# Zero-tile products in the prologue of a fused adapter, attention and expert kernel, with constant rows folded and every engine's order changed

## What was changed

22 products of the zero tile are added to TensorE's order ahead of the first scores: 12 before any other product, then 1, 2, 1, 1, 2 and 3 between the later ones. The style network's products move from the prologue to behind the first scores, and the mask products come earlier (masks(0) right behind the embedding's products). The value bias is added where the turned context is copied. The output bias rows bo and b2 become two more rows of the bf16 bias table (PARTS 72 to 74 rows), so the fp32 rows, the pair product that made them and the whole of output_start go: the feed-forward now adds onto the sum that attended() left in the bank. The style scales move from VectorE to GpSimd, two routing tiles move to PSUM, ScalarE loads a table set once more, and the orders of all four engines are changed. The diff is cut: imports of constants, part of the VectorE order and the host's packing are left out.

```diff
 # constants and tables
+ROWS = E + 2
+PARTS = 64 + ROWS
...
-    ("sty_w2", 2 * D), ("pick", E), ("b1_rep", 128), ("b2_rep", D), ("row_pair", D), ("ones", S))
+    ("sty_w2", 2 * D), ("pick", ROWS), ("b1_rep", 128), ("rows_rep", D))
...
+        def rank(b):
+            return P[5 + b][:, 408:408 + E]
+        def lead(b):
+            return P[5 + b][:, 0:E * E].rearrange("p (e f) -> p e f", e=E)
...
 # GpSimd
+            def style_scales():
+                pool.wait_ge(p_style, 2)
+                pool.wait_ge(p_soft, 3)
+                pool.tensor_tensor(gain[:, :], soft[:, 1, :], soft[:, 3, :], ALU.add).then_inc(p_gain, 1)
+                pool.wait_ge(p_gain, 1)
+                pool.tensor_scalar(style_n[:, :], gain[:, :], IN_EPS, -1.0, ALU.add, ALU.mult).then_inc(p_gg, 1)
+                pool.tensor_scalar(style_g[:, :], gain[:, :], IN_EPS, vec("ln_g"), ALU.add, ALU.mult).then_inc(p_gg, 1)
...
+            inverse_root(0, 0)
             masked()
-            inverse_root(0, 0)
             inverse_root(1, 0)
             inverse_root(0, 1)
-            biases()
             inverse_root(1, 1)
             weights1_low(0)
+            weights2_low(0)
+            biases()
+            weights2_low(1)
             weights1_low(1)
-            weights2_low(0)
             weights1_low(2)
+            weights2_low(2)
+            style_scales()
             weights1_low(3)
+            weights2_low(3)
+            inverse_root(2, 0)
+            weights2_low(4)
             weights1_low(4)
-            inverse_root(2, 0)
             weights1_low(5)
-            weights2_low(1)
+            weights2_low(5)
+            weights1_low(6)
             inverse_root(3, 0)
-            weights1_low(6)
-            weights2_low(2)
+            weights1_low(7)
+            weights2_low(6)
             inverse_root(4, 0)
-            weights1_low(7)
+            weights2_low(7)
             inverse_root(2, 1)
             hidden_low(0)
-            weights2_low(3)
             hidden_low(2)
             inverse_root(3, 1)
-            weights2_low(4)
+            hidden_low(4)
             inverse_root(4, 1)
-            hidden_low(4)
             hidden_low(6)
-            weights2_low(5)
-            weights2_low(6)
-            weights2_low(7)
             hidden_low(8)
...
 # ScalarE
-                act.activation(rows_sb[:, :], PAIR, ACT.Copy).then_inc(p_style, 1)
...
-                act.activation(ctxT[:, b, :], CTX_TURNED, ACT.Copy).then_inc(s_ctxT, 1)
+                act.activation(ctxT[:, b, :], CTX_TURNED, ACT.Identity, bias=vec("bv")).then_inc(s_ctxT, 1)
...
             sines()
-            time_sines()
-            subject_out()
-            time_silu()
             tables("gelu_and_others")
             adapter_hidden(0)
-            style_first_out()
             adapter_hidden(1)
+            tables("silu_and_others")
+            time_sines()
+            time_silu()
             tables("natural_log_exp_and_others")
+            subject_out()
             queries(0, 0)
+            values(0)
             queries(0, 1)
-            style_second_out()
             queries(0, 2)
             queries(0, 3)
-            values(0)
             exps(0)
-            style_third_out()
+            style_first_out()
             exps(1)
             turned_high(0)
+            style_second_out()
             exps(2)
+            turned_high(1)
+            style_third_out()
+            exps(3)
             style_values()
...
 # TensorE
-                pe.matmul(PAIR, vec("bv0"), mat("Wo"), start=True, stop=False)
-                pe.matmul(PAIR, mat_sb[0:2, MAT["ident"][0]:MAT["ident"][0] + 2], sml("row_pair", 2), start=False, stop=True)
...
-                pe.wait_ge(p_style, 3)
+                pe.wait_ge(p_pick, 1)
+                pe.wait_ge(p_bias, 2)
                 pe.matmul(main(b), x2T[:, b, :], ident, start=True, stop=False)
-                pe.matmul(main(b), sml("ones", 1), rows_sb[0:1, :], start=False, stop=False)
+                pe.matmul(main(b), pick[:, E + 1:E + 2].to_broadcast([PARTS, S]), bias_p[:, 128:], start=False, stop=False)
...
-            def output_start(b):
-
-                pe.matmul(main(b), x2T[:, b, :], ident, start=True, stop=False)
-                pe.matmul(main(b), ctxT[:, b, :], mat("Wo"), start=False, stop=False)
-                pe.matmul(main(b), sml("ones", 2), rows_sb[:, :], start=False, stop=False)
-
...
             def ff_down(b, part):
+                if part == 0:
+                    pe.matmul(main(b), pick[:, E:E + 1].to_broadcast([PARTS, S]), bias_p[:, 128:], start=False, stop=False, skip_group_check=True)
...
-            subject()
+            pe.wait_ge(p_idle, 1)
+            filler(P[3][:, :], 12)
             adapter_chosen()
             adapter_bias()
-            adapter_turn(0)
             adapter_down(0)
             adapter_up()
+            adapter_turn(0)
             adapter_down(1)
             adapter_out(0)
+            adapter_turn(1)
+            filler(P[3][:, :], 1)
+            adapter_out(1)
+            filler(P[3][:, :], 2)
+            subject()
+            filler(P[3][:, :], 1)
             embedding_products()
-            style_first()
-            adapter_turn(1)
-            style_second()
-            adapter_out(1)
+            filler(P[3][:, :], 1)
+            masks(0)
+            filler(P[3][:, :], 2)
             turn_normed(0)
-            masks(0)
-            masks(1)
+            filler(P[3][:, :], 3)
             project_k(0)
             project_q(0)
             project_v(0)
+            masks(1)
+            masks(2)
             scores(0)
             scores(1)
-            masks(2)
+            style_first()
+            scores(2)
+            masks(3)
+            turn_normed(1)
+            transposes(0)
+            style_second()
+            scores(3)
+            masks(4)
+            project_k(1)
+            masks(5)
+            transposes(1)
             style_third()
-            scores(2)
-            transposes(0)
-            masks(3)
+            project_v(1)
+            context(0)
             style_products()
-            scores(3)
-            transposes(1)
             transposes(2)
-            turn_normed(1)
-            context(0)
-            masks(4)
-            masks(5)
-            project_v(1)
+            masks(6)
+            transposes(3)
             project_q(1)
-            project_k(1)
-            transposes(3)
             context(1)
             scores(4)
             context(2)
             context(3)
             scores(5)
             turn_context(0)
-            masks(6)
             attended_start(0)
+            attended(0)
             masks(7)
-            attended(0)
+            scores(6)
+            ff_bias(0)
             transposes(4)
-            scores(6)
-            transposes(5)
-            ff_bias(0)
             turn_ff(0)
             scores(7)
             ff_up(0, 0)
             ff_up(0, 1)
-            output_start(0)
+            transposes(5)
             transposes(6)
             ff_down(0, 0)
             ff_down(0, 1)
+            pe.wait_ge(s_max, STEPS * 2)
+            filler(P[0][:, :], 1)
+            transposes(7)
             context(4)
-            transposes(7)
             context(5)
             ff_bias(1)
+            filler(P[0][:, :], 1)
+            turn_style(0)
             context(6)
-            turn_style(0)
-            pe.wait_ge(p_idle, 1)
-            pe.wait_ge(s_max, STEPS * 2)
+            context(7)
+            filler(P[0][:, :], 4)
+            turn_context(1)
             filler(P[0][:, :], 1)
-            context(7)
-            filler(P[0][:, :], 3)
-            turn_context(1)
             attended_start(1)
-            router(0)
             attended(1)
             expert_up(0)
             expert_up(1)
...
             turn_ff(1)
             expert_up(3)
             ff_up(1, 0)
+            router(0)
             ff_up(1, 1)
-            output_start(1)
             expert_up(4)
+            expert_down(0)
             ff_down(1, 0)
             ff_down(1, 1)
-            expert_down(0)
+            expert_down(1)
             expert_up(5)
             expert_up(6)
             turn_style(1)
-            expert_down(1)
+            expert_down(2)
             expert_up(7)
-            expert_down(2)
             expert_down(3)
+            expert_down(4)
             router(1)
             expert_up(8)
             expert_up(9)
-            expert_down(4)
             expert_up(10)
+            expert_down(5)
             expert_up(11)
-            expert_down(5)
             expert_down(6)
             expert_up(12)
             expert_down(7)
+            expert_down(8)
             expert_up(13)
-            expert_down(8)
+            expert_up(14)
             expert_down(9)
-            expert_up(14)
+            expert_down(10)
             expert_up(15)
-            expert_down(10)
```

(185 more changed lines are left out.)

22 lines of the change are left out of this document (5 added, 17 removed).

## The program it belongs to

```
x = rotate(x, theta, phi)                                   # 16 x 128 x 128, groups of four channels
# adapter
h = gelu(x @ down_W.T + down_b)                             # 32 wide
h = where(valid, h @ expert_W[idx].T + expert_b[idx], h) + domain_emb[idx]
x = ln(h @ up_W.T + up_b + x) * ln_gamma + ln_beta
# attention block
scale, shift = split(silu(sin_emb(timestep)) @ W_ada + b_ada)
x = ln(x) * (1 + scale) + shift
q, k, v = x @ Wq + bq, x @ Wk + bk, x @ Wv + bv             # 16 heads of 8
ctx = softmax(mask(q @ k.T / sqrt(8) + attention_bias)) @ v
x = x + ctx @ Wo + bo
x = x + gelu2((ln(x) * g2 + beta2) @ W1 + b1) @ W2 + b2     # 512 wide
# style and experts
h = ln(x) * ln_g + ln_b
h = (h - h.mean(1)) * rsqrt(h.var(1) + 1e-8)                # over the sequence
gamma, beta = split(relu(relu_mlp(subj_emb[subject]) @ sty_w1 + sty_b1) @ sty_w2 + sty_b2)
h = h * (softplus(gamma) + 1e-8) + beta
gates = top 2 of 8 of softmax(h @ router_w), normalised
y = sum over e of gates[e] * (relu(h @ exp_w1[e] + exp_b1[e]) @ exp_w2[e] + exp_b2[e])
out = x + y
```

## Baseline

| what | us |
|---|---|
| median of 3 runs (77.23 to 78.1) | 77.25 |
| profiled execution, its own time | 77.19 |
| its span, slowest core (the cores: 74.2 to 75.4) | 75.4 |

### Its profile

How to read it: one execution, slowest core, us unless ns; L and a number is a source line. 1 busy time by engine, 2 the same in 40 slices (tenths; PEclk the granted TensorE clock), 3 DMA queues, 4 the chain that set the end, 5 groups by cost and what they waited for, 6 DMA issues and landing times.

```text
span 75.4 us, 2042 instructions; the slowest of 8 cores (74.2 to 75.4 us)
## 1 busy us (share of the span) xinstructions
PE 64.7 (86%) x685; PEld 51.1 (68%) x685; DVE 53.0 (70%) x225; ACT 45.8 (61%) x142; POOL 37.1 (49%) x55
## 2 busy tenths in 40 slices
PE   0009999899999999999999999999999929999970
PEld 0008469474255786466895589899999829999960
DVE  4299558641696978939879877837898999633960
ACT  0611904527599798999983108897966926849000
POOL 7110403209845999029109935637599991324100
PEclk9999999999999999999999999999999999999999
DMA  0998999999999994000000000000000000010001
GB/s 14 245 148 220 267 332 346 296 361 324 353 299 319 350 356 176 0 0 0 0 9 4 0 0 0 0 9 0 0 0 9 0 0 0 4 43 0 0 0 35
DMA packets 3057, 8.52 MB, mean 113 GB/s; under 512 B 472, under 2 KB 1440, under 8 KB 2792
## 3 DMA queue, kind: packets, MB, share of 16 engines
q1 hardware_dynamic: 2820, 8.07, 34.7%
q10 hardware_dynamic: 228, 0.33, 1.7%
HBM read 8.27 MB, written 0.13 MB: 111 GB/s over the span
## 4 chain that ended last, share of the span: by engine, by line
PE 73%; DVE 11%; DMA 6%; issue 4%; POOL 2%; ACTq 1%; DVEq 0%
PE bank L696 11%; DMA sml_sb<-in_smls 6%; PE bank L812 5%; PE bank L813 5%; PE bank L843 5%; PE bank L845 5%; PE bank L844 5%; PE bank L814 5%; PE bank L712 4%; PE bank L689 3%; PE bank L775 3%; PE bank L782 3%; PE bank L839 2%; DVE pT_low L1200 2%; POOL rstd L328 2%
## 5 line engine op out<-in xcount | busy, mean ns | idle before, releaser
L503 ACT ACTIVATE hide<-bank,vec_sb 128x128 f32<-128x128 f32 x64 | 17.6, 382 | 6.2 <-PE bank L814 4.1
L328 POOL TENSOR_TENSOR rstd<-mv,neghalf 128x1 f32<-128x1 f32 x8 | 4.8, 598 | 18.0 <-DVE mv L1148 18.0
L344 POOL TENSOR_TENSOR hide_low<-hide 128x512 bf16<-128x512 f32 x8 | 8.7, 1100 | 8.0 <-ACT hide L503 8.0
L843 PE MATMUL bank<-w_sb,hide 128*128 128x128 bf16 x64 | 11.7, 219 | 0.0
L845 PE MATMUL bank<-w_sb,hide_low 128*128 128x128 bf16 x64 | 11.6, 219 | 0.0
L844 PE MATMUL bank<-w_low,hide 128*128 128x128 bf16 x64 | 11.6, 217 | 0.0
L813 PE MATMUL bank<-hT,w_low 128*128 128x128 bf16 x64 | 11.6, 220 | 0.0
L812 PE MATMUL bank<-hT,w_sb 128*128 128x128 bf16 x64 | 11.6, 220 | 0.0
L814 PE MATMUL bank<-hT_low,w_sb 128*128 128x128 bf16 x64 | 11.5, 217 | 0.0
L463 ACT ACTIVATE probs<-negs,negmax 128x128 f32<-128x128 f32 x32 | 10.2, 392 | 1.2 <-DVE negmax L1191 1.1
L696 PE MATMUL bank<-k_bd,q_g 128*128 128x512 f32 x16 | 10.2, 737 | 0.3 <-DVE k_bd L1177 0.2
(11 more groups left out here) (206 smaller groups left out, 159.4 us busy)
## 6 DMA issues: line engine op xcount, KB each, us to landing
w_sb<-in_experts SPq DMA_DIRECT2D x8, 512.0 KB, 16.9
bias_sb<-in_bias SPq DMA_DIRECT2D x2, 1024.0 KB, 11.3
mat_sb<-in_mats SPq DMA_DIRECT2D x1, 516.0 KB, 16.0
mat_sb<-in_mats SPq DMA_DIRECT2D x1, 256.0 KB, 5.4
sml_sb<-in_smls SPq DMA_DIRECT2D x1, 254.2 KB
mat_sb<-in_mats ACTq DMA_DIRECT2D x1, 240.0 KB, 3.1
mat_sb<-in_mats SPq DMA_DIRECT2D x1, 192.0 KB, 5.6
mat_sb<-in_mats SPq DMA_DIRECT2D x1, 160.0 KB, 6.2
```

Of the source, the lines that this page charges most:

```text
L344: pool.tensor_tensor(hide_low[:, slot, :], hide[:, slot, :], high(hide[:, slot, :]), ALU.subtract).then_inc(s_hl_pool, 1)
L503: ins = act.activation(hide[:, slot, col], up_bank(n)[:, col], ACT.Relu, bias=vec("exp_b1", e * FC + c, 1))
L843: pe.matmul(down_bank(n), high(hide[:, slot, tok]), high(w2), start=False, stop=False)
```

## On the chip

Faster: a run takes 5.9% less time than it did.

The changed kernel takes 72.97 us (median of 4 runs, 72.88 to 74.03) beside 77.67 us for the kernel before in the same comparison. The ratio is 0.9409, with a 95% interval of 0.931 to 0.9507. It is faster. The ratio compares only executions in the chip's fast state, and so leaves out 79.11 us of the kernel before and 74.03 us of the changed one.

The account below looks back on a forecast made before the run. TensorE, at a slow rate, was taken to bound the kernel up to the first scores and to set the pace behind the prologue; 2.5 + 0.9 + 0.8 = 4.2 us takes 77.25 to 73.0 us, range 70.9 to 75.6.

Parts of the forecast that it names:

- the attention stretch: From 20 to 40 us, where ScalarE is the fullest engine: moves forward and does not shrink.
- the hole: TensorE at 60.19 us, 1.57 us waiting for VectorE's routing and GpSimd's late weight splits: closes in part, 0.8 us.
- Zero products bring TensorE's full rate into the prologue: Twelve zero products before 5.66 us and ten in prologue gaps: doubled rate before the first real product.
- 2.5 us for the prologue: Up to the first scores: masks, projections and scores halve between 14.4 and 20.6 us, adapter's products shrink; 2.5 us taken.
- forecast 0.7 to 1: The adapter's products, ahead of the masks, projections and scores: 0.7 to 1 us less.
- forecast 1.8: Masks, projections and scores between 14.4 and 20.6 us halve: about 1.8 us less up to the end of scores(0).
- ScalarE's fifth table load: Embedding's path ahead of the scores, a 1.28 us load: costs little, as the adapter's outputs no longer wait behind it.
- 0.9 us for the output sums: TensorE behind the prologue: second output_start, 0.85 us, goes against one short bias product; bo row shrinks likewise; 0.9 us summed.
- The strongest way to the other side: Twelve products end late at half rate, small products lose the rate, fifth table load hits embedding's path: about 79 us.

## Review

### Why the total came out right, and which terms were off

The forecast was 73.0 us and the time is 72.97. The direction and the main mechanism were right, but three of its terms were off and nearly cancelled each other: some 1.0 us that the attention stretch gave, some 0.5 more from the hole, and 1.4 lost in the last store. That the total hit so closely is luck. Against the kernel before, the changed kernel gained 2.48 us up to the first exponentials, 0.96 us from there to the first expert product and 2.32 us in the expert stretch (from the first expert product to the last sum), and lost 1.4 us in the last store: 4.3 us of span.

- **Zero products bring TensorE's full rate into the prologue: right.** This is the main cause: of the 5.76 us by which the last sum starts earlier, 3.71 go with the zero products (71.01 to 67.30 us), and the other 2.05 with the new orders and the folded rows, in the expert stretch. The first two score products take 1.96 us instead of 3.69. Without the zero products the same kernel takes 75.26 us instead of 72.97, and by the first maximum it stands where it stood before the change (19.41 us against 19.12; first expert product 44.46 against 44.20). The Trainium skill says in "TensorE: Matmul & The Clock Gate", section "What's actually happening", that the throttled rate is the default and that activity releases it. The trace of the changed kernel agrees: the zero products start 0.43 us apart up to 5.42 us, and the eight adapter products behind them take 0.61 us where they had taken 1.06. How soon activity does it varies: in the kernel before with 22 zero products the rate came back only at 19.9 us, after 8.5 us in which TensorE was never idle.
- **2.5 us for the prologue: right, with one small term missing.** 2.49 us were measured at the first maximum. Against the changed kernel without its zero products, these brought 0.85 us up to the adapter's statistics (10.37 to 9.52 us; forecast 0.7 to 1) and 2.78 us up to the first maximum, so 1.93 behind the adapter (forecast 1.8). The new orders, which the forecast had at nothing here, gave 0.43 us in the adapter and lost 0.72 behind it. ScalarE's fifth table load cost nothing here, near the little that I had forecast: the product of the time embedding behind it ended at 12.03 us, and VectorE took it up at 12.92, behind other work.
- **"The attention stretch moves forward and does not shrink": wrong.** The first exponentials came 2.48 us earlier, the first expert product 3.44. I had priced the doubled rate only up to the first score product. The second one was at half rate too, and so pushed the steps behind it: from the first exponentials to those of the fourth step it took 6.25 us before, 5.13 in the changed kernel and 6.06 without the zero products. ScalarE's busy share looked full from 20 us on, but in that stretch it had been idle for 0.65 us before, and for 0.02 in the changed kernel.
- **0.9 us for the output sums, 0.8 for the hole: mechanism right, the hole under-sized.** Busy TensorE fell by 0.99 us in the expert stretch, and idle time by 1.33. The hole, 1.57 us in which TensorE waited while VectorE routed the second sequence, closed nearly whole. It came from GpSimd's late weight splits slowing VectorE's routing: with only GpSimd's order changed in the kernel before, its splits no longer stood beside that routing, the products with both inputs in SBUF that had taken 0.96 us took 0.23, the hole was gone, and the stretch fell from 28.86 to 27.46 us. Moving the one low part that TensorE waited for ahead of the routing won nothing; the hole split into 0.73 and 0.70 us. The Trainium skill, "SBUF — State Buffer", section "Who interferes with whom", says that a VectorE instruction with two SBUF inputs contends with a GpSimd instruction that reads SBUF; 0.96 us beside GpSimd's splits against 0.23 without them, for the same instruction, agrees.
- **The last store: not in the forecast at all.** On three of eight cores it took 2.6 to 2.8 us instead of 1.2, and the time is that of the slowest core. A 16 KB fetch of instructions fell right in front of the store there. In the changed kernel with its zero products cut smaller, 63 instructions more with as many columns in all, the fetch came at 62.5 us, the store took 1.2 us on every core, and the kernel took 71.59 us. Without this loss the forecast of 73.0 us would have been 1.4 us too high.
- **The strongest way to the other side (the twelve zero products end too late, and the rate falls again between the small products): a real risk.** They do end after the inputs have landed, but the adapter's first product starts at 6.32 us instead of 5.95 and makes that up. The kernel before with 22 zero products and its own orders lost the rate and took 79.86 us. That is close to the 79 that I had given for this way, but in another kernel. The changed kernel with the first twelve alone lost the rate at about 13.5 us and took 74.94 us. So the ten later zero products are needed, and with the old orders the 22 did not hold the rate on any core of the profiled execution. Nor is the changed kernel shown to be safe: in its execution of 74.03 us one core recorded a mean clock of 0.952 and a span of 72.2 us, and no trace of it was kept.

What stays open: how much the routing tiles in PSUM and VectorE's new order give. Little seems left for them. The expert stretch lost 0.99 us of busy time, which are the output sums, and 1.33 us of idle time; GpSimd's new order alone, put into the kernel before, took 1.41 us of idle time out of it. But no run changed either of the two alone. GpSimd's order alone also cost 3.4 us in a wait higher up, which the changed kernel avoids because its GpSimd reaches the splits 7.5 us earlier. Nor did a run test whether it is the waits or the lack of wide products that loses the rate, or why the instruction fetch comes 1 to 2 us later on some cores than on others.

### What to carry to other kernels

Idle time ahead of a critical, dense run of products can be filled with zero products, but the test is whether the rate still stands when the dense run starts: read the time of one known product there, not the recorded clock alone, on every core, and do not stop filling after the first run of zero products. When a stretch is priced at a new rate, follow it through the second and third product that the next engine waits for, not only the first. At the end of a short kernel look at each core's last store and at the instruction queue beside it: the number of instructions moves the fetches. Here 63 more took it off the store, and that was worth 1.4 us.

### What the runs showed of the hardware

- The granted clock was recorded as 1.00 for the whole prologue of the kernel before, although its products ran at half rate there (four score passes in 3.69 us against 1.96). In the runs where the rate rose early and fell again, the record shows the fall (0.50). The durations told the truth in all of them.
- In the kernel before, the moment when the rate doubles differs between cores: the same four score passes took from 2.36 to 3.69 us. With zero products from 1.18 us on and in the gaps they took 1.95 or 1.96 us on all eight cores.
- The rate was lost behind waits of less than a microsecond between small products: 0.35 and 0.79 us in the kernel before with 22 zero products (clock at 0.50 from about 9.7 us), 0.66 and 0.82 us in the changed kernel with the first twelve alone (from about 13.5 us). It was kept in the profiled execution of the changed kernel, where no wait on its slowest core from 6.3 us to the scores is longer than 0.2 us. In the first of these it stayed at 0.50 up to 19.9 us, although TensorE was busy without a break from 11.43 us on.
- A VectorE product of 128x64 with both inputs in SBUF took 0.96 us while GpSimd split weights from SBUF, and 0.23 us while GpSimd was idle.
- A 16 KB instruction fetch right in front of a 64 KB store made its last 4 KB come a microsecond later and the store's wait 2.7 us instead of 1.2.
